# A windowed-attention block: second norm without GpSimd scaling, groups of eight, outputs fourteen steps behind

## The chip, the cores and the metric

The kernel runs on one core of a Trainium2 chip. The metric is the device time of one execution in microseconds (us); lower is better. TensorE (PE) multiplies matrices, VectorE (DVE), ScalarE (ACT) and GpSimd (POOL) work element by element, and SyncE (SP) issues most of the DMAs.

## What is computed

The input x is 8 x 128 x 128 pixels with 32 channels, float32. A block of shifted-window attention (windows of 4 x 4, four heads, cosine similarity, a position bias) comes first, then an MLP, each with a layer norm behind it and a residual sum:

```
a = shifted_window_attention(x, ...)
x = x + layernorm(a, norm1_g, norm1_b)
h = gelu(x @ fc1_w.T + fc1_b) @ fc2_w.T + fc2_b      # 32 -> 128 -> 32 channels
x = x + layernorm(h, norm2_g, norm2_b)               # (h - mean) / sqrt(var + 1e-5) * g + b
```

## The kernel before

A short setup of some 27 us prepares weights, vectors of one value per channel (`chan`) and the position bias. Then two loops follow one another, each with 64 steps of 128 partitions x 512 float32 (256 KB). The partitions are four groups of 32 channels, the columns are pixels. The first loop, the attention, ends near 815 us; it writes its result x1 to DRAM (`x1_scratch`). The second loop, the MLP, reads x1 again and writes y.

All engines run fully unrolled lists of instructions in the order of the program and wait on semaphores. In the MLP loop each engine has a function that says what it does at step t; t runs past 63 so that late stages can finish. With s the step that is worked on, at step t:

- SP (`mlp_loads`, L574): loads x1 of s = t + MLP_LEAD (4) into the ring `m_x` of 18 buffers (L584), having waited until the addition of step s-18 is done; if a group is due, stores its roots to DRAM (L594); stores y of s = t-11 (L598) after y_ready.
- PE (`mlp_pe`, L601): first product of s = t, 32 to 128 channels, into a ring of three PSUM pairs (L612); second product of s = t-1 into one PSUM bank (L620); the fold of s = t-2 (L629), which sums the squares per pixel into the rows of the group's variance bank.
- ScalarE (`mlp_act`, L634): Gelu of s = t in two halves (L641); Square of s = t-1 (L646); if a group is due, a table load (L653), Ln of the variances (L655) and Exp with the factor -0.5 (L658), which gives 1/sqrt. The next Gelu then needs its own table again, which is loaded automatically (listed under L641).
- DVE (`mlp_dve`, L660): copies the second product out of PSUM, adding the bias, into the ring `m_f` of 18 (L664); multiplies `m_f` of s = t-10 (MLP_LAG) with its roots `m_r` into `m_t` (L670); transposes the sum of s = t-11 into Y in four pieces (L677).
- GpSimd (`mlp_pool`, L682): issues the DMA that reads the roots of s = t-8 (ROOT_LAG) from DRAM and spreads them over the channels into `m_r`, a ring of three (L690); it waits for the group's root store and until the product of step s-3 is done; then for s = t-10 multiplies `m_t` by the gain and adds the shift into `m_z` (L697) and adds x1 (L701), which gives `m_y`.

The mean needs no step of its own: the weights and bias of the second product are centred in setup. The roots of six steps (GROUP) are made together. A group is due at t = 6m+7 (`roots_due`, L568); the last, of four steps, at t = 65. So ten groups are due while Gelus still come.

Of the kernel before, what the change touches and what calls it, by code (L numbers as in the profile page):

```python
# [23 lines left out]
ALU = mybir.AluOpType  # L24
# [5 lines left out]
WS, SS = 4, 8  # L30
# [11 lines left out]
MLP_UNROLL = 18  # L42
GROUP = 6
MLP_LAG = 10
MLP_LEAD = 4
ROOT_LAG = 8
# [65 lines left out]
def window_block(nc, inputs, packed, place, out):  # L112
    ctx = ExitStack()
    with ctx:
# [24 lines left out]
        proj_b, fc2_b = sb("proj_b", [128, 1]), sb("fc2_b", [128, 1])  # L139
        ls_in, ls = sb("ls_in", [HEADS, 1]), sb("ls", [128, 1])  # L140
# [35 lines left out]
        def mlp_buf(n):  # L176
# [6 lines left out]
        m_x, m_f = sb("m_x", [128, MLP_UNROLL, COLS]), mlp_buf(MLP_UNROLL)  # L183
        hid = mlp_buf(2 * GROUPS)
        m_sq, m_r, m_t = mlp_buf(2), mlp_buf(3), mlp_buf(2)
        m_z = mlp_buf(1)[:, 0, :]
# [15 lines left out]
            m_in0 m_in1 m_in2 m_in3 m_in4 m_in5 sp_passed h_ready gelu_done f_ready f_copied msq_ready fold_done log_done root_ready  # L202
            root_out0 root_out1 root_out2 r_in0 r_in1 r_in2 pool_passed mt_done mz_done my_done y_ready y_out0 y_out1""".split()
# [307 lines left out]
        def attn_pool(eng, k, v):  # L511
# [52 lines left out]
        def group_of(k, v, lag):  # L564

            return MLP_UNROLL // GROUP * k + (v - lag) // GROUP

        def roots_due(t, v):  # L568

            if isinstance(t, int) and t >= STEPS:  # L570
                return t == STEPS + 1
            return v % GROUP == 1 and on(t, 2)

        def mlp_loads(eng, k, v):  # L574
            t = MLP_UNROLL * k + v
            if on(t, -MLP_LEAD):
                if isinstance(t, int) and t == -MLP_LEAD:
# [3 lines left out]
                wait(eng, "my_done", t + MLP_LEAD + 1 - MLP_UNROLL)  # L581
                eng.sem_inc(S["sp_passed"], 1)
                wait(eng, "h_ready", 2 * (t + MLP_LEAD + 1 - 6))
                eng.dma_start(m_x[:, (v + MLP_LEAD) % MLP_UNROLL, :],  # L584
                              x1_dram[bass.ds(t + MLP_LEAD, 1)].rearrange("o p n -> (o p) n")
                              ).then_inc(S[f"m_in{(v + MLP_LEAD) % 6}"], 16)
            if roots_due(t, v):
                m = group_of(k, v, 2)
                q = (v - 2) // GROUP % 3
                wait(eng, "root_ready", m + 1)  # L590
                if isinstance(t, int):

                    wait(eng, "mt_done", GROUP * (m - 1))
                eng.dma_start(root_dram[q].rearrange("x (j n) -> j x n", n=128), root[:, q, :]).then_inc(S[f"root_out{q}"], 16)  # L594
            if on(t, MLP_LAG + 1):
                u = (v - MLP_LAG - 1) % 2
                wait(eng, "y_ready", t - MLP_LAG)
                eng.dma_start(y_steps[bass.ds(t - MLP_LAG - 1, 1)].rearrange("o p f -> (o p) f"), Y[:, u, :]  # L598
                              ).then_inc(S[f"y_out{u}"], 16)

        def mlp_pe(eng, k, v):  # L601
            t = MLP_UNROLL * k + v
            if on(t, 0):
                wait(eng, f"m_in{v % 6}", 16 * (3 * k + v // 6 + 1))
                for p in range(2):
                    if isinstance(t, int) and t == 0 and p == 1:
# [4 lines left out]
                    for g in (2 * p, 2 * p + 1):  # L611
                        mm = nc.tensor.matmul(h_pair(2 * v + p)[:, g % 2, :], w1[32 * g:32 * g + 32, :],  # L612
                                              m_x[32 * g:32 * g + 32, v % MLP_UNROLL, :], start=True, stop=True)
                    mm.then_inc(S["h_ready"], 1)
            if on(t, 1):

                wait(eng, "gelu_done", 2 * t)
                wait(eng, "f_copied", t - 1)
                for g in range(GROUPS):
                    mm = nc.tensor.matmul(f_bank[32 * g:32 * g + 32, :], w2[:, :], hid[:, 4 * ((v - 1) % 2) + g, :],  # L620
                                          start=True, stop=True, skip_group_check=True)
                mm.then_inc(S["f_ready"], 1)
            if on(t, 2):

                n = (v - 2) % GROUP
                wait(eng, "msq_ready", t - 1)
                wait(eng, "log_done", group_of(k, v, 2))
                for j in range(4):
                    mm = nc.tensor.matmul(var_bank[32 * j:32 * j + 32, :], cst["c_fold"][:, 32 * n:32 * n + 32],  # L629
                                          m_sq[:, v % 2, j * 128:(j + 1) * 128], start=(n == 0), stop=True,  # L630
# [3 lines left out]
        def mlp_act(eng, k, v):  # L634
            t = MLP_UNROLL * k + v
            if on(t, 0):
                for p in range(2):
                    wait(eng, "h_ready", 2 * t + p + 1)
                    wait(eng, "f_ready", t - 1)
                    first = 4 * (v % 2) + 2 * p  # L640
                    nc.scalar.activation(hid[:, first:first + 2, :], h_pair(2 * v + p), ACT.Gelu, bias=fc1_b[:, 0:1]  # L641
                                         ).then_inc(S["gelu_done"], 1)
            if on(t, 1):
                wait(eng, "f_copied", t)
                wait(eng, "fold_done", t - 2)
                nc.scalar.activation(m_sq[:, (v - 1) % 2, :], m_f[:, (v - 1) % MLP_UNROLL, :], ACT.Square  # L646
                                     ).then_inc(S["msq_ready"], 1)
            if roots_due(t, v):

                m = group_of(k, v, 2)  # L650
                q = (v - 2) // GROUP % 3
                last = isinstance(t, int) and t >= STEPS
                nc.scalar.preload_act_table_set("natural_log_exp_and_others")  # L653
                wait(eng, "fold_done", STEPS if last else GROUP * (m + 1))
                nc.scalar.activation(log_var[:, :], var_bank, ACT.Ln, bias=ln_eps[:, 0:1]).then_inc(S["log_done"], 1)  # L655
                wait(eng, "log_done", m + 1)
                wait(eng, f"root_out{q}", 16 * (k + (v - 2) // MLP_UNROLL))
                nc.scalar.activation(root[:, q, :], log_var[:, :], ACT.Exp, scale=-0.5).then_inc(S["root_ready"], 1)  # L658

        def mlp_dve(eng, k, v):  # L660
            t = MLP_UNROLL * k + v
            if on(t, 1):
                wait(eng, "f_ready", t)
                nc.vector.tensor_scalar(m_f[:, (v - 1) % MLP_UNROLL, :], f_bank, fc2_b[:, 0:1], None, ALU.add  # L664
                                        ).then_inc(S["f_copied"], 1)
            if on(t, MLP_LAG):
                w = (v - MLP_LAG) % 3
                wait(eng, f"r_in{w}", 16 * (MLP_UNROLL // 3 * k + (v - MLP_LAG) // 3 + 1))
                wait(eng, "mz_done", t - MLP_LAG - 1)
                nc.vector.tensor_tensor(m_t[:, (v - MLP_LAG) % 2, :], m_f[:, (v - MLP_LAG) % MLP_UNROLL, :], m_r[:, w, :],  # L670
                                        ALU.mult).then_inc(S["mt_done"], 1)
            if on(t, MLP_LAG + 1):
                u = (v - MLP_LAG - 1) % 2
                wait(eng, "my_done", t - MLP_LAG)
                wait(eng, f"y_out{u}", 16 * pair(k, v, MLP_LAG + 1, MLP_UNROLL))
                for i in range(TILES):
                    last = nc.vector.transpose(  # L677
                        Y[:, u, i * 128:(i + 1) * 128],
                        m_y[:, u, i * 128:(i + 1) * 128].rearrange("p (w s r) -> p s r w", s=WS, r=WS))
                last.then_inc(S["y_ready"], 1)  # L680

        def mlp_pool(eng, k, v):  # L682
            t = MLP_UNROLL * k + v
            if on(t, ROOT_LAG):
                lag = ROOT_LAG
                q, n, w = (v - lag) // GROUP % 3, (v - lag) % GROUP, (v - lag) % 3
                wait(eng, f"root_out{q}", 16 * (k + (v - lag) // MLP_UNROLL + 1))
                wait(eng, "mt_done", t - lag - 2)
                rows = root_dram[q, GROUPS * n:GROUPS * n + GROUPS, :]
                eng.dma_start(m_r[:, w, :],  # L690
                              rows.unsqueeze(1).broadcast_to([GROUPS, C, COLS])).then_inc(S[f"r_in{w}"], 16)
            if on(t, MLP_LAG):
                u = (v - MLP_LAG) % 2
                wait(eng, "mt_done", t - MLP_LAG + 1)
                wait(eng, "my_done", t - MLP_LAG)
# [3 lines left out]
                wait(eng, "mz_done", t - MLP_LAG + 1)  # L699
                wait(eng, "y_ready", t - MLP_LAG - 1)  # L700
                nc.gpsimd.tensor_tensor(m_y[:, u, :], m_z, m_x[:, (v - MLP_LAG) % MLP_UNROLL, :], ALU.add  # L701
# [172 lines left out]
```

## Time and profile before

| | us |
|---|---|
| median of three runs | 1093.18 (1084.83 to 1096.35) |
| the profiled execution | 1088.28 |
| its span, first to last instruction | 1086.4 |

Busy time over the span: PE 959.6 (88%), DVE 894.3 (82%), GpSimd 838.6 (77%), ScalarE 723.7 (67%). The mean granted clock of PE is 0.948 of full speed. These shares are means over both loops; for the MLP the views are taken from its own stretch, 815 us to the end.

How to read the rows: a line of the timeline gives the start, the duration, the engine, the line of the kernel, the operation, what it writes and reads, how many instructions are merged, and in brackets the idle time before it with what ended it. SPq and POOLq are the sequencers that issue DMAs. In the list of waits each row names who waited for whom, the total, the number of times and the longest. Releasers are inferred from semaphores.

### The profile page before, as it was taken

How to read it: one execution, taken by the hardware profiler on the slowest of the kernel's cores; microseconds unless marked ns; L12 is line 12 of the kernel's file. 1: busy time of each engine (PE TensorE's matmuls, PEld its weight loads, DVE VectorE, ACT ScalarE, POOL GpSimd, SP SyncE). 2: the span in 40 equal slices, each digit the busy share in tenths (PEclk: the TensorE clock that was granted, in tenths of full speed). 3: DMA queues.
4: the chain of work that ended last, by engine and by line, in shares of the span. 5: the costliest groups of instructions: out<-in, count | busy, mean ns of one | idle time of the engine just before them, and what ended most of it. 6: DMA issues, size and time to landing. Idle time of an engine off the chain costs nothing.

```text
span 1086.4 us, 30059 instructions
## 1 busy us (share of the span) xinstructions
PE 959.6 (88%) x11162; PEld 495.4 (46%) x11162; DVE 894.3 (82%) x1897; ACT 723.7 (67%) x1073; POOL 838.6 (77%) x1097
## 2 busy tenths in 40 slices
PE   2899999999999999999999999999848889887860
PEld 1455555555555555555555555555523222222210
DVE  1699999999999999999999999999851577776766
ACT  0566666666766666666666666666537989888860
POOL 4588888888888888888888888888830477677777
PEclk9999999999999999999999999999987988889875
DMA  5222222222222222222222222222113567777654
GB/s 46 51 48 80 61 66 68 75 63 64 82 61 63 71 74 62 65 82 61 65 66 78 62 66 74 68 64 73 42 40 117 167 204 220 217 224 219 201 171 155
DMA packets 80532, 104.19 MB, mean 96 GB/s; under 512 B 33764, under 2 KB 35204, under 8 KB 80388
## 3 DMA queue, kind: packets, MB, share of 16 engines
q1 hardware_dynamic: 62420, 85.37, 27.7%
q0 software_dynamic: 17584, 16.90, 5.5%
q8 instruction: 90, 1.47, 0.6%
q14 instruction: 54, 0.44, 0.1%
q10 hardware_dynamic: 384, 0.00, 0.0%
HBM read 51.04 MB, written 34.28 MB: 79 GB/s over the span
## 4 chain that ended last, share of the span: by engine, by line
PE 49%; DVE 12%; issue 12%; ACT 11%; DMA 8%; POOL 6%; SPq 1%; POOLq 0%; DVEq 0%; ACTq 0%
PE bank L274 14%; DMA placed<-root_scratch 8%; PE bank L339 6%; PE bank L331 6%; PE bank L294 6%; PE bank L317 5%; PE bank L324 5%; DVE PT L407 4%; ACT r_a L394 4%; DVE smax L456 4%; ACT r_a L396 4%; POOL m_y L701 3%; PE bank L612 2%; POOL placed L697 2%; PE bank L620 1%
## 5 line engine op out<-in xcount | busy, mean ns | idle before, releaser
L541 POOL TENSOR_SCALAR placed<-kn,const_sb 128x512 f32<-128x512 f32 x512 | 343.0, 692 | 7.9 <-DVE kn L498 7.9
L274 PE MATMUL bank<-placed,PT 128*32 128x144 f32 x4096 | 152.6, 289 | 22.1 <-DVE PT L407 6.0
L519 POOL TENSOR_TENSOR o_sum<-OT 128x256 f32<-128x256 f32 x128 | 94.0, 734 | 99.9 <-DVE OT L439 99.9
L274 PEld LDWEIGHTS bank<-placed,PT 128*32 128x32 f32 x4096 | 116.4, 110 | 86.3 <-issue 59.8
L641 ACT ACTIVATE placed<-bank,fc_b 128x1024 f32<-128x1024 f32 x128 | 135.4, 1114 | 13.3 <-PE bank L612 13.0
L294 PEld LDWEIGHTS bank<-placed,qm 128*32 128x32 f32 x4096 | 104.0, 109 | 80.1 <-issue 80.1
L294 PE MATMUL bank<-placed,qm 128*32 128x128 f32 x4096 | 138.4, 276 | 0.0
L612 PE MATMUL bank<-m_x,w 32*128 32x512 f32 x512 | 111.7, 732 | 17.8 <-DMA m_x<-x_scratch 9.3
L530 POOL TENSOR_SCALAR qm<-qn,rows_scale 128x512 f32<-128x512 f32 x128 | 88.2, 701 | 26.6 <-DVE qn L486 23.1
L664 DVE TENSOR_SCALAR placed<-bank,fc_b 128x512 f32<-128x512 f32 x64 | 46.5, 727 | 65.8 <-PE bank L620 65.8
L428 DVE TENSOR_TENSOR On<-bank,rdenm 128x256 f32<-128x256 f32 x256 | 94.4, 408 | 2.3
L439 DVE STREAM_TRANSPOSE OT<-On 128x512 f32<-128x512 f32 x128 | 91.1, 711 | 4.4
L385 ACT ACTIVATE r_k<-bank,norm_bias 128x512 f32<-128x512 f32 x64 | 44.0, 688 | 74.7 <-PE bank L331 74.7
L462 DVE TENSOR_TENSOR P<-bank,smax 128x512 f32<-128x512 f32 x128 | 88.5, 691 | 4.4
L620 PE MATMUL bank<-placed,w 128*32 128x512 f32 x512 | 77.9, 683 | 12.8 <-DVE placed L664 12.6
L373 ACT ACTIVATE r_q<-bank,norm_bias 128x512 f32<-128x512 f32 x64 | 44.0, 688 | 67.7 <-PE bank L317 67.6
L690 POOL DMA_DIRECT2D placed<-root_scratch x64 | 44.9, 701 | 57.2 <-DMA root_scratch<-root 57.2
L407 DVE STREAM_TRANSPOSE PT<-P 128x512 f32<-128x512 f32 x128 | 87.9, 687 | 0.7 <-ACT P L350 0.5
L456 DVE TENSOR_REDUCE smax<-bank 128x32 f32<-128x512 f32 x128 | 87.0, 680 | 0.0
L701 POOL TENSOR_TENSOR m_y<-placed,m_x 128x512 f32<-128x512 f32 x64 | 81.7, 1277 | 5.7
L554 POOL TENSOR_TENSOR x<-ln_z,xT 128x512 f32<-128x512 f32 x64 | 81.5, 1273 | 5.3
L350 ACT ACTIVATE P<-P 128x512 f32<-128x512 f32 x128 | 79.2, 619 | 7.4 <-DVE P L462 7.4
(106 smaller groups left out, 1890.3 us busy)
## 6 DMA issues: line engine op xcount, KB each, us to landing
X<-x SPq DMA_DIRECT2D x64, 256.0 KB, 2.8
placed<-v_sb SPq DMA_DIRECT2D x512, 32.0 KB, 2.0
x_scratch<-x SPq DMA_DIRECT2D x64, 256.0 KB, 2.2
m_x<-x_scratch SPq DMA_DIRECT2D x64, 256.0 KB, 4.4
placed<-root_scratch POOLq DMA_DIRECT2D x64, 256.0 KB, 6.1
y<-Y SPq DMA_DIRECT2D x64, 256.0 KB, 4.3
root_scratch<-root SPq DMA_DIRECT2D x11, 64.0 KB
const_sb<-constants SPq DMA_DIRECT2D x1, 639.5 KB
```

The costliest lines, as they stand in the source:

```text
L274: mm = nc.tensor.matmul(bank[32 * g:32 * g + 32, 6 + n // 2, (n % 2) * VW:(n % 2 + 1) * VW], PT[:, st * 128 + g * 32:st * 128 + g * 32 + 3 ...
L294: mm = nc.tensor.matmul(s_ps[half][32 * jw:32 * jw + 32, cols(n)], qm[:, u, w, :, :].rearrange("p b n -> p (b n)"), kblk[:, u, w, :], star ...
L407: nc.vector.transpose(PT[:, cols], P[:, cols]).then_inc(S["pt_ready"], 1)
L428: last = nc.vector.tensor_tensor(On[:, half, n * 256:(n + 1) * 256].rearrange("p (n h d) -> p n h d", n=2, d=HD), bank[:, 6 + n, 0:2 * VW] ...
L439: nc.vector.transpose(OT[:, half, :], On[:, half, :]).then_inc(S["ot_ready"], 1)
L456: nc.vector.tensor_reduce(smax[:, half, :], s_ps[half].rearrange("p (c m) -> p c m", m=N), AX_X, ALU.max).then_inc(S["max_done"], 1)
L519: nc.gpsimd.tensor_tensor(o_sum[:, half * 256:(half + 1) * 256].rearrange("p (w n) -> p w n", n=N), o[:, 0], o[:, 1], ALU.add).then_inc(S[ ...
L541: last = nc.gpsimd.tensor_scalar(kblk[:, v % 2, :, j * N:(j + 1) * N], kn[:, v % 2, :].rearrange("p (w m) -> p w m", m=N), cst["c_mask_row ...
L612: mm = nc.tensor.matmul(h_pair(2 * v + p)[:, g % 2, :], w1[32 * g:32 * g + 32, :], m_x[32 * g:32 * g + 32, v % MLP_UNROLL, :], start=True, ...
L620: mm = nc.tensor.matmul(f_bank[32 * g:32 * g + 32, :], w2[:, :], hid[:, 4 * ((v - 1) % 2) + g, :], start=True, stop=True, skip_group_check ...
L641: nc.scalar.activation(hid[:, first:first + 2, :], h_pair(2 * v + p), ACT.Gelu, bias=fc1_b[:, 0:1]).then_inc(S["gelu_done"], 1)
L701: nc.gpsimd.tensor_tensor(m_y[:, u, :], m_z, m_x[:, (v - MLP_LAG) % MLP_UNROLL, :], ALU.add).then_inc(S["my_done"], 1)
```

## The change

The gain and the shift of the second norm leave GpSimd. The gain goes into DVE's product, now a `scalar_tensor_tensor` (m_f times gain times root). The shift goes into x1: the attention adds B1 + B2 (`x1_shift`) where it added B1, and `fc1_b` loses fc1_w times B2, so that the Gelu sees the same value. GpSimd only adds `m_t` and `m_x`. Groups have eight steps: the fold matrix gets eight blocks, a group is due at t = 8m+9, and there are eight full groups, the last due at t = 65. MLP_LAG goes from 10 to 14, ROOT_LAG from 8 to 12, MLP_LEAD from 4 to 3. The rings `m_x`, `m_f` (18) and `m_r` (3) stay. Step functions take t alone.

```diff
-MLP_UNROLL = 18
-GROUP = 6
-MLP_LAG = 10
-MLP_LEAD = 4
-ROOT_LAG = 8
+F_RING, X_RING = 18, 18
+GROUP = 8
+MLP_LAG = 14
+MLP_LEAD = 3
+ROOT_LAG = 12
...
-                nc.gpsimd.tensor_scalar(ln_z[:, :], ln_t[:, :], chan[:, G1:G1 + 1], chan[:, B1:B1 + 1],
+                nc.gpsimd.tensor_scalar(ln_z[:, :], ln_t[:, :], chan[:, G1:G1 + 1], x1_shift[:, 0:1],
...
+        def group_due(t):
+
+            s = t - 2
+            return s // GROUP if 0 <= s < STEPS and (s % GROUP == GROUP - 1 or s == STEPS - 1) else None
+
+        def mlp_loads(eng, t):
+            s = t + MLP_LEAD
+            if 0 <= s < STEPS:
...
+                wait(eng, "my_done", s + 1 - X_RING)
+                wait(eng, "h_ready", 2 * (s - 5))
+                eng.dma_start(m_x[:, s % X_RING, :], x1_dram[bass.ds(s, 1)].rearrange("o p n -> (o p) n")
+                              ).then_inc(S[f"m_in{s % 6}"], 16)
+            m = group_due(t)
+            if m is not None:
                 wait(eng, "root_ready", m + 1)
...
+                wait(eng, "mt_done", GROUP * (m - 2))
+                eng.dma_start(root_dram[m % 3].rearrange("x (j n) -> j x n", n=128), root[:, m % 3, :]
+                              ).then_inc(S[f"root_out{m % 3}"], 16)
+            s = t - MLP_LAG - 1
+            if 0 <= s < STEPS:
+                wait(eng, "y_ready", s + 1)
...
+            s = t - MLP_LAG
+            if 0 <= s < STEPS:
+                wait(eng, f"r_in{s % 3}", 16 * (s // 3 + 1))
+                wait(eng, "my_done", s - 1)
+                nc.vector.scalar_tensor_tensor(m_t[:, s % 2, :], m_f[:, s % F_RING, :], chan[:, G2:G2 + 1],
+                                               m_r[:, s % 3, :], ALU.mult, ALU.mult).then_inc(S["mt_done"], 1)
...
-                carrier(eng)
-                nc.gpsimd.tensor_scalar(m_z, m_t[:, u, :], chan[:, G2:G2 + 1], chan[:, B2:B2 + 1],
-                                        ALU.mult, ALU.add).then_inc(S["mz_done"], 1)
...
+            s = t - MLP_LAG
+            if 0 <= s < STEPS:
+                wait(eng, "mt_done", s + 1)
+                wait(eng, "y_ready", s - 1)
+                nc.gpsimd.tensor_tensor(m_y[:, s % 2, :], m_t[:, s % 2, :], m_x[:, s % X_RING, :], ALU.add
                                         ).then_inc(S["my_done"], 1)
...
+            nc.tensor.matmul(bank[:, 1, 2:3], w_src[:, 3 * C:3 * C + HIDDEN], chan_in[:, B2:B2 + 1], **one)
...
+            nc.vector.tensor_tensor(x1_shift[:, :], bank[:, 0, B1:B1 + 1], chan[:, B2:B2 + 1], ALU.add)
+            nc.vector.tensor_tensor(fc1_b[:, :], fc1_b[:, :], bank[:, 1, 2:3], ALU.subtract)
```

## Rows read from the trace of the kernel before

**Rows 1.** By stretch: busy time of each engine, granted clock, DMA share, GB/s.

```profile
900.00:950.00 50.00, 43.04 (x336) 14.04 (x328) 36.22 (x83) 42.57 (x49) 35.69 (x41) 0.86 0.74 217
```

**Rows 2.** List of waits, 852 to 1046 us: total, times, longest.

```profile
POOL placed L690 <- DMA root_scratch<-root: 23.2, 9, 3.6
DVE placed L670 <- DMA placed<-root_scratch: 22.6, 22, 2.2
```

**Rows 3.** Timeline of ScalarE: Gelu pairs, and one pause between them.

```profile
847.98 2.12 ACT L641 ACTIVATE placed<-bank,fc_b 128x1024 f32<-128x1024 f32 x2
851.72 2.10 ACT L641 ACTIVATE placed<-bank,fc_b 128x1024 f32<-128x1024 f32 x2
...
928.45 1.28 ACT L653 ACT_TABLE_LOAD   x1
...
930.48 1.28 ACT L641 ACT_TABLE_LOAD   x1
931.77 2.12 ACT L641 ACTIVATE placed<-bank,fc_b 128x1024 f32<-128x1024 f32 x2
...
934.30 2.12 ACT L641 ACTIVATE placed<-bank,fc_b 128x1024 f32<-128x1024 f32 x2
...
939.30 2.12 ACT L641 ACTIVATE placed<-bank,fc_b 128x1024 f32<-128x1024 f32 x2 [0.94 <-PE bank L612]
...
1023.28 2.12 ACT L641 ACTIVATE placed<-bank,fc_b 128x1024 f32<-128x1024 f32 x2
1028.16 2.12 ACT L641 ACTIVATE placed<-bank,fc_b 128x1024 f32<-128x1024 f32 x2 [0.82 <-PE bank L612]
...
1046.60 2.12 ACT L641 ACTIVATE placed<-bank,fc_b 128x1024 f32<-128x1024 f32 x2
```

**Rows 4.** Chain of waits that ended last: start, duration, what.

```profile
921.47 7.57 DMA placed<-root_scratch
929.06 0.70 DVE placed L670
930.00 0.76 POOL placed L697
930.85 1.26 POOL m_y L701
```

**Rows 5.** DMA issues in 850-900, 1000-1046, 1046-1087: count, size, median us to landing.

```profile
placed<-root_scratch POOLq DMA_DIRECT2D x13, 256.0 KB, 6.5
...
placed<-root_scratch POOLq DMA_DIRECT2D x13, 256.0 KB, 5.9
...
placed<-root_scratch POOLq DMA_DIRECT2D x10, 256.0 KB, 5.6
```

**Rows 6.** Timeline of GpSimd: the additions of slot 64 and of the last.

```profile
1054.60 1.73 POOL L701 TENSOR_TENSOR m_y<-placed,m_x 128x512 f32<-128x512 f32 x1
...
1081.44 1.26 POOL L701 TENSOR_TENSOR m_y<-placed,m_x 128x512 f32<-128x512 f32 x1
```

**Rows 7.** Groups by line, 800 to 1060: count, busy, mean ns, idle before.

```profile
L701 POOL TENSOR_TENSOR m_y<-placed,m_x 128x512 f32<-128x512 f32 x56 | 71.7, 1279 | 5.0
...
L670 DVE TENSOR_TENSOR placed<-placed 128x512 f32<-128x512 f32 x57 | 51.8, 909 | 23.6 <-DMA placed<-root_scratch 23.3
...
L653 ACT ACT_TABLE_LOAD x11 | 14.1, 1283 | 0.2
```

**Rows 8.** Timeline of SP's queue: two loads of x1.

```profile
940.77 0.36 SPq L584 DMA_DIRECT2D m_x<-x_scratch  x1
...
943.67 0.37 SPq L584 DMA_DIRECT2D m_x<-x_scratch  x1
```

**Rows 9.** Line L584, the loads of x1, over the whole run.

```profile
DMA to landing us min/median/max: 2.6/4.4/7.3
```

**Rows 10.** Timeline of the setup: a small product, a small VectorE operation.

```profile
16.39 0.56 PE L750 MATMUL bank<-ls_in,const_sb 4*128 4x1 f32 x2
...
20.37 0.15 DVE L805 TENSOR_SCALAR ls<-bank 128x1 f32<-128x1 f32 x1
```

More of the change, by code:

```diff
@@ L605, in mlp_pe @@
+            s = t - MLP_LAG - 1
+            if 0 <= s < STEPS:
+                wait(eng, "y_ready", s + 1)
+                eng.dma_start(y_steps[bass.ds(s, 1)].rearrange("o p f -> (o p) f"), Y[:, s % 2, :]
+                              ).then_inc(S[f"y_out{s % 2}"], 16)
+        def mlp_pe(eng, t):
+            if t < STEPS:
+                wait(eng, f"m_in{t % 6}", 16 * (t // 6 + 1))
                 for p in range(2):
-                    if isinstance(t, int) and t == 0 and p == 1:
+                    if t == 0 and p == 1:
@@ L639, in mlp_act @@
                     wait(eng, "f_ready", t - 1)
-                    first = 4 * (v % 2) + 2 * p
-                    nc.scalar.activation(hid[:, first:first + 2, :], h_pair(2 * v + p), ACT.Gelu, bias=fc1_b[:, 0:1]
+                    first = 4 * (t % 2) + 2 * p
+                    nc.scalar.activation(hid[:, first:first + 2, :], h_pair(2 * t + p), ACT.Gelu, bias=fc1_b[:, 0:1]
                                          ).then_inc(S["gelu_done"], 1)
[L643 to L652, printed above, removed]
+            s = t - 1
+            if 0 <= s < STEPS:
+                wait(eng, "f_copied", s + 1)
+                wait(eng, "fold_done", s - 1)
+                nc.scalar.activation(m_sq[:, s % 2, :], m_f[:, s % F_RING, :], ACT.Square).then_inc(S["msq_ready"], 1)
+            m = group_due(t)
+            if m is not None:
@@ L653, in mlp_act @@
                 nc.scalar.preload_act_table_set("natural_log_exp_and_others")
-                wait(eng, "fold_done", STEPS if last else GROUP * (m + 1))
+                wait(eng, "fold_done", min(GROUP * (m + 1), STEPS))
                 nc.scalar.activation(log_var[:, :], var_bank, ACT.Ln, bias=ln_eps[:, 0:1]).then_inc(S["log_done"], 1)
                 wait(eng, "log_done", m + 1)
-                wait(eng, f"root_out{q}", 16 * (k + (v - 2) // MLP_UNROLL))
-                nc.scalar.activation(root[:, q, :], log_var[:, :], ACT.Exp, scale=-0.5).then_inc(S["root_ready"], 1)
@@ L660, in mlp_dve @@
[L660 to L664, printed above, removed]
-                                        ).then_inc(S["f_copied"], 1)
[L666 to L675, printed above, removed]
+                wait(eng, f"root_out{m % 3}", 16 * (m // 3))
@@ L736, in _ @@
             schedule(sp, lambda k, v: attn_loads(sp, k, v), ATTN_UNROLL, 4)
-            for first in range(-MLP_LEAD, 0):
-                mlp_loads(sp, -1, MLP_UNROLL + first)
-            schedule(sp, lambda k, v: mlp_loads(sp, k, v), MLP_UNROLL, MLP_LAG + 2)
+            for t in range(-MLP_LEAD, STEPS + MLP_LAG + 1):
+                mlp_loads(sp, t)
             for u in range(2):
@@ L771, in _ @@
             schedule(pe, lambda k, v: attn_pe(pe, k, v), ATTN_UNROLL, 3)
-            schedule(pe, lambda k, v: mlp_pe(pe, k, v), MLP_UNROLL, 2)
+            for t in range(STEPS + 2):
+                mlp_pe(pe, t)
         @block.scalar
@@ L786, in _ @@
             schedule(act, lambda k, v: attn_act(act, k, v), ATTN_UNROLL, 3)
-            schedule(act, lambda k, v: mlp_act(act, k, v), MLP_UNROLL, 2)
+            for t in range(STEPS + 2):
+                mlp_act(act, t)
         @block.vector
@@ L849, in _ @@
             schedule(dve, lambda k, v: attn_dve(dve, k, v), ATTN_UNROLL, 4)
-            schedule(dve, lambda k, v: mlp_dve(dve, k, v), MLP_UNROLL, MLP_LAG + 2)
+            for t in range(STEPS + MLP_LAG + 1):
+                mlp_dve(dve, t)
         @block.gpsimd
@@ L856, in _ @@
             schedule(pool, lambda k, v: attn_pool(pool, k, v), ATTN_UNROLL, 3)
-            schedule(pool, lambda k, v: mlp_pool(pool, k, v), MLP_UNROLL, MLP_LAG + 2)
+            for t in range(STEPS + MLP_LAG):
+                mlp_pool(pool, t)
 def kernel(**inputs):
```

116 lines of the change are left out of this document (45 added, 71 removed).

## The prediction

> **What bounds it.** The change touches only the second loop, the MLP, from about 815 us to the end of the span. Times are us from the span's start; "step t" is one turn of that loop, in which every engine does its share for a different step. I read the table by stretch first, then the waits of this loop, ScalarE's order of time, the chain of waits, and the landings of the DMAs.
>
> In a middle stretch no engine is full: PE is busy 43 of 50 us, ScalarE 43, DVE 36, GpSimd 36, with a granted clock of 0.86 [rows 1]. So the bound is a cycle of waits. The waits name two candidates, both at the normalization: DVE's product L670 waits 22.6 us for the broadcast of the root from DRAM, and GpSimd waits 23.2 us, nine times, for the root's store [rows 2].
>
> ScalarE shows the pace. With nothing in the way one pair of Gelu follows the other after 2.53 us (931.77 to 934.30). Once in six steps the pair gives way to a pause: table load 928.45, Ln, Exp, table load 930.48, next Gelu 931.77, so 3.32 us [rows 3]. It happens at t=7, 13 to 61: ten times while steps still come. Behind each pause the third pair is late (934.30 to 939.30 instead of 2.53). Nine such gaps, from 847.98-851.72 to 1023.28-1028.16, lie between 2.51 and 5.07 and have a mean of 4.20, so 1.67 us over the pace [rows 3]. PE stood still in the pause, and the stretch's clock of 0.86 [rows 1] says that part of it ran at 1.2 and not 2.4 GHz; I take the lateness as part of a pause's price: 3.32 + 1.67 = 5.0 us.
>
> The rest is the broadcast's loop. m_r has three buffers, so from one product to the third after it run: landing, L670, L697, L701, next issue. In the chain of waits the load issued at 921.47 takes 7.57, the product starts 929.06, the scaling 930.00, the addition 930.85 and takes 1.26 [rows 4]. The next load can go at 932.11, 3.07 us behind the landing. Median landings of the four stretches of the steady part are 6.5, 6.7, 6.2 and 5.9 (first and last in [rows 5]), mean 6.3: (6.3 + 3.07) / 3 = 3.12 us a step, 0.59 over ScalarE's pace. The turn of the loop that holds a pause hides this, so 3 of 6 steps pay: 27 in nine groups, 16.0 us.
>
> Check: from the Gelu of t=10 (851.72) to the addition of slot 64 (1054.60 [rows 6]) pass 202.9 us. 54 x 2.53 = 136.6, nine pauses 29.9, their lateness 15.0, the loop 16.0: 197.5. The 5.4 left is one passage from a Gelu to its slot's addition. The model holds, so I use it for after.
>
> **The change.** *Pauses.* Groups of eight: due at t=9, 17 to 57, seven instead of ten in the run (64 steps make eight full groups; the last falls behind the last Gelu, as before). Saved: 3 x 5.0 = 15.0. Bounds: lateness from 0 to 2.5 each, so 10 to 18. The rows show no time between a load's 1.28 us and what follows it [rows 3, 7]. The Trainium skill, page "ScalarE: Activation LUTs", section "What ACT_TABLE_LOAD costs", adds a drain of some 1.38 us to each switch; by that three pauses would be worth 8.3 more (an estimate from that page), and the forecast would be 1072. The trace disagrees, so its 3.32 stands.
>
> *Scaling.* L697 goes (64 x 0.76); its gain goes into x1_shift and fc1_b in setup. Only what lies in the loop counts: 930.85 - 930.00 = 0.85 [rows 4]. The product becomes a scalar_tensor_tensor with the same two SBUF inputs: not shown. Below: L670 alone, 0.70 [rows 4]; above: its mean of 0.91, stretched where GpSimd's addition lies beside it [rows 7]. I take 0.75, nearest the first, since the addition now starts directly behind the product and is over (1.28 [rows 7]) before DVE is through its output transposes and next copy. The loop's rest is 3.07 - 0.85 + 0.05 = 2.27, so (6.3 + 2.27) / 3 = 2.86, 0.33 over the pace. After a pause three steps are free; the other five of eight pay: 1 before the first pause with outputs, 5 x 5, 3 of the last six: 29 x 0.33 = 9.5, against 16.0. Bounds: 0, and 21.9 with the longest landing in the chain (7.57).
>
> *Lags.* Outputs begin at slot 14. Four more Gelu pairs without outputs: 851.72 + 4 x 2.53 = 861.8. From there to slot 64's addition: 50 x 2.53 = 126.5, six pauses 19.9 and 10.0, loop 9.5, passage 5.4 - 0.85: 170.4, so 1032.2 instead of 1054.60. Then 13 additions instead of 9 are left, the tail. Before, they took 26.84 (1054.60 to 1081.44 [rows 6]), 2.98 each; by the loop with this stretch's landing of 5.6 [rows 5], (5.6 + 3.07) / 3 = 2.89. After: (5.6 + 2.27) / 3 + 0.09 = 2.71, times 13 = 35.3. Last addition 1067.5 instead of 1081.44: 13.9 earlier. Bounds of a tail step: 2.53 and 2.98, so 33 to 39.
>
> *Root.* Its store is issued at SP's slot 8m+9 and its first broadcast at 8m+12, three slots, against one before. So the 23.2 us of GpSimd's wait [rows 2] end; I cost that at nothing, as it lay under ScalarE's pause and the late products, when DVE had nothing to multiply. Without that cover 2.6 us each. The added guards (additions two groups old) are long past.
>
> *x1 three ahead.* SP waits for y_ready before it loads the next x1. Now the load for step s leaves about when it left for s+1: 940.77 and 943.67 come 6.5 and 4.4 us behind the Gelus of 934.30 and 939.30 [rows 3, 8]. So landing and first product have four steps. 4.4 + 4.4 (median [rows 9]) = 8.8 fits in 10.1; 6.5 + 7.3 doesn't. I cost it at nothing, since pauses lie in half of the windows, and price it as a rival. Behind a late x1 queue PE's second products, so DVE's copy and every output.
>
> *Setup.* One more small fp32 product on PE (two instructions, 0.56 together) and two small DVE operations of 0.15 with a wait [rows 10]: +0.8; bounds 0 and 2. The attention is as it was.
>
> **Sum.** -13.9 + 0.8 = -13.1. The profiled execution took 1088.28 (span 1086.4), so it becomes 1075.2. It lies 4.9 under the median of the runs, 1093.18; carried to that: 1080.1.
>
> **Rivals.** (a) *The landing grows.* The same bytes move in less time. For it: 6.5 and 5.9 in the steady part, 5.6 in the emptier tail [rows 5]; against: no clear order within the steady stretches. At 7.0, and 6.3 in the tail: 29 x 0.56 - 9.5 = +6.7 and 13 x 0.23 = +3.0: 1090. The Trainium skill, "DMA: Bandwidth & Descriptors", section "Latency and other measured facts", says that memory latency goes from 0.2 to 2 us at high load; 1.8 more would make it 1097 by an estimate from that page.
>
> (b) *The steps don't get shorter.* If the pauses lie under something slower, a step stays at 3.66 (1046.60 + 2.53 - 851.72 over 54 [rows 3]) and only the tail grows: 861.8 + 50 x 3.66 = 1044.8 against 1049.1 is -4.3, tail +8.5, passage and setup 0: +4, 1097. Against it: the groups follow one another as the pauses plus the loop say.
>
> (c) *x1 late, the other side.* One mechanism: four steps must hold 6.5 us and the landing. From a landing of 6.7 in the steps without pause (13.2 / 4 = 3.3, 0.44 over my 2.86, 29 times) the gain is gone; from 8.2 it is slower by 1%: 1104. Against it: median 4.4, longest 7.3 [rows 9], and the list of waits of this stretch has none for x1.
>
> (d) *More than that.* The loop's waits vanish, 9.5 less: 1070.6.
>
> **Chances.** Forecast 0.50 (its own range 1073 to 1089), (a) 0.15, (b) 0.11, (c) 0.09, (d) 0.15. About 1% is what a measurement here can tell from no change, so faster means under 1082.2: three quarters of the forecast, (d) and a little of (a): 0.55. Slower by over 1%: two thirds of (c) and a trace of (b): 0.07. The rest, 0.38, within. Range 1064 to 1098: from (d) with the upper bound of the pauses to (b).
>
> **What would show it.** Seven table loads to Ln before the last Gelu; third pairs as late as before; Gelu pairs outside pauses at 2.5 to 2.9; no GpSimd wait for the root's store; L670's successor near 0.75 and still waiting for the broadcast, but less; last Gelu near 1025 and 13 further additions about 2.7 apart. Wrong if x1 landings end PE's idle time, if broadcasts land at 7 or more, or if Gelus stay 3.6 apart on average.

## The result and the profile after

After takes 1084.94 us (median of 14 runs) where before takes 1092.16 (median of 14): ratio 0.9945, interval 0.992 to 0.997. That is 6 us less (3.3 to 8.7), a little under half of the 13.1 forecast. It lies inside the range. It is less than the 1% below which the prediction spoke of no change, though the interval leaves no change out. The span of the profiled execution is 1079.8 instead of 1086.4.

In the MLP, ScalarE's timeline of after shows one whole pause, the third pair behind another, and the first and last Gelu. The answer to [rows 3]:

```profile
824.46 3.12 ACT L632 ACTIVATE placed<-bank,fc_b 128x1024 f32<-128x1024 f32 x3 [8.79 <-PE bank L602]
...
904.77 1.28 ACT L641 ACT_TABLE_LOAD   x1
...
908.09 2.12 ACT L632 ACTIVATE placed<-bank,fc_b 128x1024 f32<-128x1024 f32 x2
910.62 2.12 ACT L632 ACTIVATE placed<-bank,fc_b 128x1024 f32<-128x1024 f32 x2
913.13 2.13 ACT L632 ACTIVATE placed<-bank,fc_b 128x1024 f32<-128x1024 f32 x2
...
918.35 2.12 ACT L632 ACTIVATE placed<-bank,fc_b 128x1024 f32<-128x1024 f32 x2
923.26 2.12 ACT L632 ACTIVATE placed<-bank,fc_b 128x1024 f32<-128x1024 f32 x2 [1.95 <-PE bank L602]
...
1021.61 2.12 ACT L632 ACTIVATE placed<-bank,fc_b 128x1024 f32<-128x1024 f32 x2
1026.47 2.12 ACT L632 ACTIVATE placed<-bank,fc_b 128x1024 f32<-128x1024 f32 x2 [0.80 <-PE bank L602]
...
1034.87 2.12 ACT L632 ACTIVATE placed<-bank,fc_b 128x1024 f32<-128x1024 f32 x2 [0.70 <-PE bank L602]
```

The pause is as before (904.77 to 908.09, 3.32 us). Behind this one the third pair is not late (2.51), but it is behind the other six, 3.72 to 5.06, as at 1026.47 (4.86). The mean of the seven is 4.06, where before had 4.20. There too TensorE ran at 1.2 and not 2.4 GHz for a part of the time: from 1016 to 1028 the granted clock is 0.72, and the eight instructions of the second product take 1.94 us at 1022.25 and 1.07 at 1026.35.

Between the pauses time is lost as well: the pair of 923.26 comes 4.91 after its predecessor, and ScalarE waited 1.95 of that for the first product. TensorE's timeline says why that product was late:

```profile
916.93 1.19 PE L602 MATMUL bank<-m_x,w 32*128 32x512 f32 x8
922.09 1.14 PE L602 MATMUL bank<-m_x,w 32*128 32x512 f32 x8 [2.75 <-DMA m_x<-x_scratch]
```

PE stood 2.75 us for x1. The waits of after, 852 to 1046, answer to [rows 2] (total, times, longest):

```profile
POOL placed L676 <- DMA root_scratch<-root: 39.5, 1, 39.5
PEld bank L602 <- DMA m_x<-x_scratch: 27.2, 20, 3.0
DVE placed L658 <- DMA placed<-root_scratch: 26.1, 26, 2.2
PE bank L602 <- DMA m_x<-x_scratch: 21.8, 19, 2.8
```

GpSimd's wait for the root's store is down to the first fill. The product's wait for the broadcast has not shrunk but grown, 22.6 to 26.1, and PE now waits 21.8 us for x1, for which the list of before has no row. The landings of the DMAs have grown as well. First before, then after, each from 862 to 1030 (issues, size, median us to landing):

```profile
placed<-root_scratch POOLq DMA_DIRECT2D x45, 256.0 KB, 6.3
y<-Y SPq DMA_DIRECT2D x45, 256.0 KB, 4.3
m_x<-x_scratch SPq DMA_DIRECT2D x45, 256.0 KB, 4.7
```

```profile
placed<-root_scratch POOLq DMA_DIRECT2D x46, 256.0 KB, 7.3
m_x<-x_scratch SPq DMA_DIRECT2D x46, 256.0 KB, 6.1
y<-Y SPq DMA_DIRECT2D x45, 256.0 KB, 5.1
```

All three kinds land later: +1.0, +1.4, +0.8. One thing that changed is when they are issued. Near 920 us, in the sequencers' timelines, before:

```profile
920.35 0.34 SPq L598 DMA_DIRECT2D y<-Y  x1
920.79 0.36 SPq L584 DMA_DIRECT2D m_x<-x_scratch  x1
...
921.47 0.70 POOL L690 DMA_DIRECT2D placed<-root_scratch  x1
```

and after:

```profile
920.04 0.34 SPq L589 DMA_DIRECT2D y<-Y  x1
920.48 0.38 SPq L578 DMA_DIRECT2D m_x<-x_scratch  x1
...
920.09 0.69 POOL L676 DMA_DIRECT2D placed<-root_scratch  x1
```

Before, scaling and addition held the broadcast back: it went 1.12 us behind the y store and 0.68 behind the x1 load. After, all three leave within 0.45 us. Over the steps from 865 to 1030 these are also the medians: 1.12 and 0.68 before; after, the y store leaves 0.13 ahead of the broadcast and the x1 load 0.30 behind it.

The single costs came as said. The product is 749 ns, and GpSimd's additions of slot 64 and of the last step answer to [rows 6]:

```profile
L658 DVE SCALAR_TENSOR_TENSOR placed<-placed,chan 128x512 f32<-128x512 f32 x58 | 43.4, 749 | 30.1 <-DMA placed<-root_scratch 30.0
```

```profile
1040.09 1.27 POOL L683 TENSOR_TENSOR m_y<-placed,m_x 128x512 f32<-128x512 f32 x1 [0.52 <-DVE placed L658]
...
1074.76 1.27 POOL L683 TENSOR_TENSOR m_y<-placed,m_x 128x512 f32<-128x512 f32 x1 [0.63 <-DVE placed L658]
```

From the first Gelu to the last addition pass 250.3 us; before it was 261.5 (819.95 to 1081.44).

### The profile page after: what moved, and what is told of

It is laid out like the page before. It is cut to its first block, busy times and chain, and to the rows that moved or that the text cites. A ratio compares the mean times of both kernels' runs of the same rounds, so it can differ in the third digit from the quotient of the medians.

```text
span 1079.8 us, 29896 instructions
## 1 busy us (share of the span) xinstructions
PE 943.7 (87%) x11164; PEld 490.3 (45%) x11164; DVE 892.2 (83%) x1899; ACT 713.3 (66%) x1061; POOL 788.9 (73%) x1033
## 4 chain that ended last, share of the span: by engine, by line
PE 47%; DVE 15%; ACT 13%; issue 10%; DMA 10%; POOL 2%; SPq 1%; DVEq 0%; POOLq 0%; ACTq 0%
PE bank L274 14%; DMA placed<-root_scratch 7%; PE bank L339 6%; PE bank L331 6%; PE bank L294 6%; DVE PT L407 4%; ACT r_a L394 4%; DVE smax L456 4%; PE bank L317 4%; ACT r_a L396 4%; PE bank L324 4%; ACT placed L632 3%; PE bank L602 2%; DMA m_x<-x_scratch 2%; PE bank L611 1%
## 5 line engine op out<-in xcount | busy, mean ns | idle before, releaser
L602 PE MATMUL bank<-m_x,w 32*128 32x512 f32 x512 | 96.8, 710 | 36.4 <-DMA m_x<-x_scratch 31.1
L448 DVE STREAM_TRANSPOSE xT<-X 128x128 f32<-128x128 f32 x256 | 83.5, 367 | 0.0
L394 ACT ACTIVATE r_a<-bank,ln_eps 128x512 f32<-128x512 f32 x64 | 44.1, 689 | 59.2 <-PE bank L339 59.2
```

What stands on the lines that cost most here:

```text
L602: mm = nc.tensor.matmul(h_pair(2 * t + p)[:, g % 2, :], w1[32 * g:32 * g + 32, :], m_x[32 * g:32 * g + 32, t % X_RING, :], start=True, sto ...
```

## The experiments

Every edit is against after, every ratio against before, with its 95% interval; us saved are one minus the ratio times the median of before in the same runs (1090.1 to 1091.3). Landings are medians from 862 to 1030 in the order broadcast, x1, y; waits are from 852 to 1046.

### The two halves of the change

```diff
-GROUP = 8
-MLP_LAG = 14
-MLP_LEAD = 3
-ROOT_LAG = 12
+GROUP = 6
+MLP_LAG = 10
+MLP_LEAD = 4
+ROOT_LAG = 8
```

> Only the scaling moved: groups of six, lags 10 and 8, x1 four ahead as before. By the prediction's terms: loop 27 x (3.12 - 2.86) = -7, passage -0.9, tail 9 x (2.98 - 2.71) = -2.4, setup +0.8: -9.5, ratio 0.991. Theory L: the broadcast's landing grows and gives most of it back: -3 or less, ratio 0.997 or more. If the start of the MLP is what is late (theory S, the shift's instructions in setup and attention), first Gelu is near 824 instead of 820.

Measured: 0.9940 (0.9917 to 0.9964), 6.5 us saved. The broadcast is issued as in after, 0.13 behind y and 0.30 ahead of x1 (medians). The landings lie between those of before and after, and PE has no wait for x1:

```profile
placed<-root_scratch POOLq DMA_DIRECT2D x48, 256.0 KB, 6.8
m_x<-x_scratch SPq DMA_DIRECT2D x47, 256.0 KB, 5.3
```

```diff
-                nc.vector.scalar_tensor_tensor(m_t[:, s % 2, :], m_f[:, s % F_RING, :], chan[:, G2:G2 + 1],
-                                               m_r[:, s % 3, :], ALU.mult, ALU.mult).then_inc(S["mt_done"], 1)
+                nc.vector.tensor_tensor(m_t[:, s % 2, :], m_f[:, s % F_RING, :], m_r[:, s % 3, :],
+                                        ALU.mult).then_inc(S["mt_done"], 1)
...
+                nc.gpsimd.tensor_scalar(m_z, m_t[:, s % 2, :], chan[:, G2:G2 + 1], chan[:, B2:B2 + 1],
+                                        ALU.mult, ALU.add).then_inc(S["mz_done"], 1)
```

> Groups of eight, lags 14 and 12 and x1 three ahead, but the scaling stays on GpSimd as in the kernel before, and no instruction for the shift. By the prediction's terms: pauses -15.0, loop 29 x 0.59 = 17.1 instead of 16.0, tail 13 x 2.98 instead of 9 x 2.98 = +11.9: -2, ratio 0.998. Theory D (the three transfers of a step, loads of x1 and roots and the store of y, land later as steps get shorter, and that takes the place of whatever wait is removed): the three pauses give back under 8, ratio 1.000 to 1.008, with waits for x1 of 10 us or more in the list.

Measured: 0.9936 (0.9906 to 0.9966), 7.0 saved; landings 6.6, 4.8, 5.0. With x1 three ahead PE waits for it although its landing is nearly that of before (4.7):

```profile
PE bank L602 <- DMA m_x<-x_scratch: 11.8, 10, 2.9
```

The first half falls short of the 9.5 expected; the second, groups and lags alone, brings 5 more than the 2 expected. Why is not separated: GpSimd's wait for the root's store, costed at nothing, ends in it too, and DVE's products take 0.76 on the mean where before has 0.90 (862 to 1030). Each half alone brings what both bring together (6.0, interval 3.3 to 8.7). Their sum, 13.5 (about 9.3 to 17.7, from the two intervals), is near the forecast's 13.1: the gains are there one at a time, but they don't add.

### Where the landings come from

A useless scaling of a constant tile, 0.76 us, between the addition and the next broadcast's issue puts that issue back to nearly where it was; a store of half of each y takes bytes away and leaves the order of issues.

```diff
+                wait(eng, "mz_done", s)
+                nc.gpsimd.tensor_scalar(m_z, cst_in, chan[:, G2:G2 + 1], chan[:, B2:B2 + 1], ALU.mult, ALU.add
+                                        ).then_inc(S["mz_done"], 1)
```

> The changed kernel with a useless GpSimd scaling of one 128x512 tile (0.77 us) between each addition and the next broadcast's issue. It puts the issue about where it stood in e6, behind the y store and level with the x1 load, and makes the loop of the root buffers 0.77 longer. Theory B (the landings grew because without the scaling the broadcast is issued 0.13 us behind the y store and 0.30 us ahead of the x1 load in nearly every step, so the three transfers meet): landings in 862 to 1030 fall to 6.7 or less for the broadcast and 5.2 or less for x1, and the time is within 3 us of the changed kernel (ratio 0.992 to 0.997). If the landings belong to the changed kernel for another reason: they stay at 7.2 to 7.6 and 5.8 to 6.4 and the time is 6 to 11 us longer (0.77 / 3 for 29 to 42 steps): ratio 1.000 or more.

```diff
-                eng.dma_start(y_steps[bass.ds(s, 1)].rearrange("o p f -> (o p) f"), Y[:, s % 2, :]
+                eng.dma_start(y_steps[bass.ds(s, 1)].rearrange("o p f -> (o p) f")[:, 0:256], Y[:, s % 2, 0:256]
```

> The changed kernel storing only half of the columns of each y (the other half of the output is left out): 128 KB less of some 790 KB per step. Theory D: landings fall (x1 from 6.1 to 5.2 or less, broadcast from 7.3 to 6.6 or less in 862 to 1030), waits for x1 fall under 10, and first to last Gelu gets 4 to 8 shorter. If the landings have another cause: within 2 of 210.4.

The late issue gives 0.9953 (0.9931 to 0.9976), the half store 0.9909 (0.9883 to 0.9934). Landings, the late issue first:

```profile
m_x<-x_scratch SPq DMA_DIRECT2D x45, 256.0 KB, 5.4
placed<-root_scratch POOLq DMA_DIRECT2D x45, 256.0 KB, 6.7
y<-Y SPq DMA_DIRECT2D x44, 256.0 KB, 4.9
```

```profile
placed<-root_scratch POOLq DMA_DIRECT2D x46, 256.0 KB, 7.6
m_x<-x_scratch SPq DMA_DIRECT2D x46, 256.0 KB, 5.8
y<-Y SPq DMA_DIRECT2D x45, 128.0 KB, 4.7
```

With the broadcast issued 0.90 behind y and 0.47 behind x1 (medians), it lands in 6.7 instead of 7.3 and x1 in 5.4 instead of 6.1, and 0.76 us of useless work in each step costs about 1 us in all, less than the intervals tell apart. So moving the issue takes back 0.6 of the broadcast's 1.0, half of x1's 1.4 (5.4 misses the 5.2 that was set for it) and 0.2 of y's 0.8. With fewer bytes (180 GB/s instead of 219 in this stretch) the broadcast lands no sooner and x1 0.3 sooner. The half store's profile has 215.0 us from the first to the last Gelu, which neither expectation allows. It also leaves the packets as many as they were (26089 against 26613), so it speaks against the bytes and not against the packets.

All sixteen profiles agree on the place. In the nine with the issue as in after, 0.12 to 0.13 behind y and 0.30 to 0.31 ahead of x1, the broadcast lands in 6.8 to 7.7. In the six with the issue 0.6 or more from the y store, behind it or ahead, it lands in 6.3 to 6.7. (With four root buffers, below, the issue is 0.10 ahead of y and lands in 6.7.) The place of the issue thus makes about half or more of the broadcast's longer landing. The rest goes with the groups and lags (6.8 with the scaling's half alone, 7.3 with both); why is open.

### The price of a pause

```diff
-                nc.scalar.preload_act_table_set("natural_log_exp_and_others")
...
-                nc.scalar.activation(log_var[:, :], var_bank, ACT.Ln, bias=ln_eps[:, 0:1]).then_inc(S["log_done"], 1)
+                nc.scalar.copy(log_var[:, :], var_bank).then_inc(S["log_done"], 1)
...
-                nc.scalar.activation(root[:, m % 3, :], log_var[:, :], ACT.Exp, scale=-0.5).then_inc(S["root_ready"], 1)
+                nc.scalar.copy(root[:, m % 3, :], log_var[:, :]).then_inc(S["root_ready"], 1)
```

> The changed kernel with Ln and Exp replaced by copies of the same tiles, so that no table is loaded in the run of the MLP: a pause is 0.7 us instead of 3.32 and has no clock drop behind it (the roots are wrong numbers). If a pause is worth its 5.0 us as the prediction had it: seven pauses in the run of Gelus, 25 to 30 us less from the first Gelu to the last (210.4). Theory D: the transfers are the bound by then, and 15 or less comes back, with waits for x1 and for the broadcast well over 21.8 and 26.1.

Measured: 0.9787 (0.9753 to 0.9821), 23.2 saved, 17.2 more than after. Over seven pauses that is 2.5 each (1.8 to 3.1 by the intervals), where two table loads alone are 2.57 [rows 7]. In its profile the Gelus take 200.0 us from first to last, 10.4 less, where 25 to 30 were expected if a pause is worth 5.0. The time of the pauses doesn't all come back, and the waits for the transfers grow:

```profile
DVE placed L657 <- DMA placed<-root_scratch: 33.0, 24, 3.8
PE bank L602 <- DMA m_x<-x_scratch: 32.9, 26, 3.1
```

Against after (26.1 and 21.8), the transfers take a good part of what ScalarE no longer needs.

### The shift in the setup

No shift at all (no extra product, no two DVE operations, no x1_shift), then the shift computed in setup and not added in the attention:

```diff
-                nc.gpsimd.tensor_scalar(ln_z[:, :], ln_t[:, :], chan[:, G1:G1 + 1], x1_shift[:, 0:1],
+                nc.gpsimd.tensor_scalar(ln_z[:, :], ln_t[:, :], chan[:, G1:G1 + 1], chan[:, B1:B1 + 1],
```

> The changed kernel without the shift of the second norm: no x1_shift, no extra product, no correction of fc1_b; setup and attention as before (the output lacks that shift). Theory S (those instructions make the MLP start 4.5 us late): first Gelu at about 820 instead of 824.46, time 4 us under the changed kernel, ratio 0.990. If only the 0.7 us of setup is theirs and the rest is how the attention's end falls: ratio 0.994, first Gelu anywhere from 820 to 825.

> The changed kernel with all of the setup for the shift, but the attention adds the old shift again (the output lacks the shift of the second norm). If it is the operand in the attention's scaling that makes the MLP start late: first Gelu at about 821 instead of 824.5. If it is the setup's instructions, which put the engines of the attention into another phase: first Gelu at 824 to 825 as in the changed kernel.

Measured: 0.9922 (0.9894 to 0.9950) and 0.9938 (0.9913 to 0.9964). Both intervals hold after's 0.9945. The first Gelu came at 820.5 and 823.2. In the twelve profiles with the shift in use, after's among them, it lies between 819.1 and 824.9; without any shift at 820.0 (before), 820.5 and 821.5. The means are 822.3 and 820.7. So after's 824.46 is mostly the spread of single executions.

### One loop deeper

x1 one step further ahead, then a fourth root buffer:

```diff
-F_RING, X_RING = 18, 18
-MLP_LEAD = 3
+F_RING, X_RING = 18, 19
+MLP_LEAD = 4
```

> The changed kernel with the x1 load four ahead again and a ring of 19 buffers for it; nothing else. Theory X (the load three ahead is what the steady part lost): TensorE's waits for x1 (21.8 us of L602 between 852 and 1046 in the changed kernel) fall under 5, and first to last Gelu, 210.4 us there, gets 5 to 7 shorter: about 0.989 of the kernel before. Theory L (the landings grew because the same bytes move in less time, and the loop of the three root buffers is the bound): the waits for x1 fall too, but the product's wait for the broadcast (26.1) grows by as much, first to last Gelu is at most 2 shorter: about 0.993.

```diff
-ROOT_LAG = 12
+ROOT_LAG = 11
-        m_sq, m_r, m_t = mlp_buf(2), mlp_buf(3), mlp_buf(2)
+        m_sq, m_r, m_t = mlp_buf(2), mlp_buf(4), mlp_buf(2)
...
-                wait(eng, "mt_done", s - 2)
+                wait(eng, "mt_done", s - 3)
```

> The changed kernel with four buffers for the spread roots and their load three slots ahead of the addition (ROOT_LAG 11) instead of two. Theory L: the product's wait for the broadcast (26.1 us) falls under 8, first to last Gelu (210.4) is 5 or more shorter, and the last 13 additions take under 30 instead of 34.7: about 0.984 of before. Theory X: the steady part stays within 2 us since x1 takes over as the releaser, and only the tail gains about 6: about 0.989.

Measured: 0.9922 (0.9893 to 0.9952) and 0.9974 (0.9947 to 1.0001); the second misses both of its theories. x1 further ahead has no wait for x1 left, and its profile has 207.1 us from the first to the last Gelu instead of 210.4, between the two theories; by the times its gain over after, 2.5 us, can't be told from none. With four root buffers the waits for the broadcast are gone, and two others stand in their place:

```profile
POOL placed L676 <- DMA root_scratch<-root: 64.4, 7, 39.6
...
DVE Y L665 <- DMA y<-Y: 26.6, 22, 3.4
```

The broadcast, one slot earlier, meets the root's store (24.8 us over six groups), and DVE waits for one of the two y buffers.

### The broadcast issued ahead of the addition

With the outputs a slot later, the issue that waits for the product of step s stands ahead of the addition of step s. First that alone, then with x1 four ahead (and y in the attention's input tile), then, as an edit of the second, with four y buffers:

```diff
-F_RING, X_RING = 18, 18
-MLP_LAG = 14
+F_RING, X_RING = 18, 19
+MLP_LAG = 15
```

> The changed kernel with MLP_LAG 15 and 19 buffers for x1: in each slot GpSimd now issues the broadcast as soon as the product has freed the buffer and adds afterwards. So the broadcast leaves some 1.2 us ahead of the y store and the x1 load, and the addition (1.27) is out of the loop of the root buffers. Theory B: landings of 6.7 or less and 5.2 or less, the product's wait for the broadcast (26.1) falls under 10, first to last Gelu (210.4) is 6 or more shorter, one more slot in the tail: ratio 0.988 or less. Otherwise: the wait falls by the shorter loop alone, landings stay over 7 and about 6, waits for x1 (21.8) grow: ratio 0.991 to 0.996.

```diff
-F_RING, X_RING = 18, 18
-MLP_LAG = 14
-MLP_LEAD = 3
+F_RING, X_RING = 18, 20
+MLP_LAG = 15
+MLP_LEAD = 4
...
-        Y = sb("Y", [128, 2, COLS])
+        Y = X
```

> As e11, with x1 loaded four ahead (20 buffers; the output tile Y takes the place of the attention's input tile to make room). Theory B: no wait for x1 and few for the broadcast are left, so the Gelus go at their own pace outside the pauses: first to last Gelu 198 to 203, ratio 0.982 to 0.986. Otherwise within 2 us of e11.

```diff
-        Y = X
+        Yt = [X[:, 0, :], X[:, 1, :], P[:, 0:512], P[:, 512:1024]]
...
-                wait(eng, f"y_out{s % 2}", 16 * (s // 2))
+                wait(eng, f"y_out{s % 4}", 16 * (s // 4))
```

> As e12, with four buffers for y on its way out instead of two (two tiles that the attention no longer needs are added). In e11 and e12 the waits for the broadcast were gone and the time was not: DVE then waited 21 to 23 us for the store of y two steps back. Theory Y (each of the three transfers closes a loop of its own, and the one that is shortest of buffers sets the step): the wait for y vanishes, first to last Gelu falls from 216.0 in e12 to 205 or less, the tail's 13 additions from 38.8 to 34 or less: ratio 0.988 or less. Theory T (the transfers themselves are the bound, whatever waits for them): another wait takes its place, first to last Gelu stays within 3 us of e12.

Measured: 1.0024 (1.0004 to 1.0045), 1.0047 (1.0026 to 1.0068), 0.9948 (0.9928 to 0.9968). Landings in the first are 6.3, 5.3 and 5.2, and no wait for the broadcast is in the list; DVE waits 21.7 us for y there and PE 19.9 for x1; in the second DVE waits 22.8 for y. Both miss what was expected. The third has no wait for y and is still no faster than after. Its timeline of GpSimd and then of DVE:

```profile
917.98 0.69 POOL L676 DMA_DIRECT2D placed<-root_scratch  x1 [1.10 <-DVE placed L658]
918.69 1.28 POOL L683 TENSOR_TENSOR m_y<-placed,m_x 128x512 f32<-128x512 f32 x1
```

```profile
918.50 0.71 DVE L652 TENSOR_SCALAR placed<-bank,fc_b 128x512 f32<-128x512 f32 x1
919.13 1.41 DVE L658 SCALAR_TENSOR_TENSOR placed<-placed,chan 128x512 f32<-128x512 f32 x1
920.46 1.21 DVE L665 STREAM_TRANSPOSE P<-m_y 128x128 f32<-128x128 f32 x4
921.59 0.71 DVE L652 TENSOR_SCALAR placed<-bank,fc_b 128x512 f32<-128x512 f32 x1
```

The addition starts 0.69 us later, behind the issue, and so runs beside DVE's next product, which takes 1.41 instead of 0.75. Copy, product and transposes then fill DVE in this step: 3.09 us (918.50 to 921.59), with no idle time between them. Most steps between two pauses take 3.07 to 3.11. The mean product from 862 to 1030 is 1255 ns in this kernel, 1007 in the first of the three.

### All loops deeper, the order of issue as in after

First x1 five ahead and four y buffers, then x1 four ahead, four y buffers, four root buffers and the outputs a slot later, so that the root's store keeps its three slots (ring of x1 and y buffers as in the first):

```diff
-F_RING, X_RING = 18, 18
-MLP_LEAD = 3
+F_RING, X_RING = 18, 20
+MLP_LEAD = 5
...
-        Y = sb("Y", [128, 2, COLS])
+        Yt = [X[:, 0, :], X[:, 1, :], P[:, 0:512], P[:, 512:1024]]
```

> The changed kernel with x1 loaded five ahead (20 buffers) and four buffers for y; broadcast and product as they are. Theory Y: the loop of the root buffers is left as the only bound, with its landing of about 7.3: first to last Gelu 204 to 207 instead of 210.4: ratio 0.989 to 0.991. Theory T: as the changed kernel, 0.994.

```diff
-MLP_LAG = 14
-MLP_LEAD = 3
+MLP_LAG = 15
+MLP_LEAD = 4
...
-        m_sq, m_r, m_t = mlp_buf(2), mlp_buf(3), mlp_buf(2)
+        m_sq, m_r, m_t = mlp_buf(2), mlp_buf(4), mlp_buf(2)
...
-                wait(eng, "mt_done", s - 2)
+                wait(eng, "mt_done", s - 3)
```

> All three loops get a buffer more: x1 four ahead (20 buffers), four root buffers with the broadcast issued three slots ahead of the addition (ROOT_LAG 12, MLP_LAG 15), four buffers for y. Theory Y: no wait for a transfer is left in the list beyond 5 us, the Gelus follow at 2.53 outside the pauses: first to last Gelu 195 to 200 (63 x 2.53 + 7 x 5.0 = 194), the tail's 13 additions under 30: ratio 0.975 to 0.981. Theory T: landings grow to 8 or more, first to last Gelu 205 or more: ratio 0.988 or more.

Measured: 0.9873 (0.9839 to 0.9907), 13.9 saved, and 0.9742 (0.9712 to 0.9773), 1062.15 us, 28.2 saved. The second beats both kernels. It has 200.0 us from the first to the last Gelu and 28.6 in the tail, as theory Y said, and a time a little under what it said; it waits more than the 5 us expected. Its landings and two of its waits:

```profile
placed<-root_scratch POOLq DMA_DIRECT2D x51, 256.0 KB, 7.7
m_x<-x_scratch SPq DMA_DIRECT2D x45, 256.0 KB, 7.0
```

```profile
DVE placed L658 <- DMA placed<-root_scratch: 10.0, 11, 2.3
...
PE bank L602 <- DMA m_x<-x_scratch: 4.7, 5, 2.2
```

Its landings are longer than after's and it moves 230 GB/s where after moves 219. With four root buffers the loop is (7.7 + 2.27) / 4 = 2.49 a step, under ScalarE's 2.53. So neither the landing as such nor the bytes are the limit of after: each transfer closes a loop through its own ring of buffers, and a ring that is deep enough makes a landing of 7 us nearly harmless. Before with the same rings was not run, so these 28.2 us are not the worth of the change.

## Why the prediction was right in direction and wrong in size

**Held.** The direction and the range. Seven table loads to Ln before the last Gelu. The product at 0.75, for the reason given: no addition lies beside it, and the longest of 48 takes 0.77. The pause on ScalarE's timeline: 3.32, and third pairs nearly as late as before. GpSimd's wait for the root's store is gone; what that was worth is not separated. The tail, 13 additions in 34.67 against 35.3, held in part by luck: I had a landing of 5.6 in it, and from 1040 to 1079 it was 6.2, which makes 2.91 a step by my sum and not the 2.67 that was measured. Two of my three signs of being wrong showed: PE's idle time ends with x1, and the broadcast lands at over 7.

**The step that failed: the landing stays 6.3.** I took 0.80 us out of the broadcast's loop and left its landing. But the loop's work was also what kept the broadcast's issue behind the y store and the x1 load. Now it coincides with them and lands in 7.3: (7.3 + 2.27) / 3 = 3.19 a step by my sum, where before had (6.3 + 3.07) / 3 = 3.12. I said that the product would wait less for the broadcast; it waits more, 26.1 instead of 22.6. The timeline gives the size. From the fifteenth Gelu (867.70) to the last (1034.87, where I had said near 1025) pass 167.2 us. Less 49 x 2.53, six pauses of 3.32 and their lateness (8.4 in all), 14.8 are left for the loop, with the waits for x1 in it. I had 9.5; before, counted the same way from 851.72 to 1046.60, has 15.9. So this term saved about 1 us and not 6.5. The passage from a Gelu to its slot's addition made up for a part: 2.7 where I had 4.55. Rival (a) named the size (7.0), from another cause, the same bytes in less time; the rate hardly changed (216 and 219 GB/s from 862 to 1030), the half store speaks against that cause and the late issue for the place.

**The second step that failed: x1 three ahead, at nothing.** My condition was that 6.5 or 4.4 us and the landing fit in 10.1. The median that I took for the landing, 4.4, is that of all loads; in the steady stretch it was 4.7. With the scaling left in place x1 landed in 4.8 and PE already waited 11.8 us for it: 6.5 + 4.8 doesn't fit. The coincidence then took the landing to 6.1, with which neither fits (12.6 and 10.5), and PE's waiting to 21.8. That is the mechanism of rival (c), at a landing under its threshold of 6.7, and it takes a part of the gain and not all: one step further ahead these waits are gone, and the time is 2.5 us less, within the intervals.

**A price that depends on the rest: 5.0 for a pause.** On ScalarE's timeline of after a pause still costs 3.32 + 1.53. But removing the tables of all seven saves 2.5 each, which makes 7.5 for three and not 15.0, and without pauses the broadcast and x1 are waited for more (33.0 and 32.9 us). I read this as their catching up while ScalarE pauses. With all rings deeper, 63 x 2.53 and seven pauses of 5.0 make 194 of the 200.0 us that were measured, so there the price fits. So it seems that the two terms I added, pauses and loop, pay for one another. What three pauses fewer brought in after alone was not run; groups and lags without the rest brought 5 more than my terms say.

**The start.** I costed the setup at 0.8; after's first Gelu is 4.5 later than before's. The runs on the shift don't show that it costs anything beyond their intervals, and twelve profiles with it spread over 5.8 us. How much of those 4.5 the shift makes stays open. Without them, from the first Gelu to the last addition, after gained 11.2 of the 13.9 that I forecast for the last addition; by the times it gained 6.0 of 13.1. That difference is within what single executions vary, so the ratios carry the verdict, and the sizes read from the one profile are estimates.

**Three side sums that don't come out.** The upper bound of the loop is 29 x 0.75 = 21.8 and not 21.9. Rival (a)'s 1097 leaves out the tail, with which it is 1105. (d) with the upper bound of the pauses is 1067.6, and the range begins at 1064. The forecast rests on none of them.

**What was not settled.** Why issues within 0.45 us of one another make each landing longer. Shown is that moving one of them does it; that this is a queueing in the DMA engines, by packets or otherwise, is only argued. Open too are the part of the landing that goes with the groups and lags, and how far the division of the missing time in the one profile of after holds for its other executions.

## What to carry to other kernels

When work is taken out of a loop that a DMA closes, see when the next issue will then fall beside the issues of the other queues: the removed work may have been their spacing. Before steps are made shorter, give each transfer its ring: the steps between issue and use, times the new step, must exceed the landing and the work between, for every transfer in the step, or the gain goes to the next shortest ring. And gains that were measured or priced one at a time, each under the other's cover, don't add: 6.5 and 7.0 made 6.0 together, while three deeper rings at once brought 22 more, where one step more for x1 alone brought 2.5, not clear of nothing, and a fourth root buffer alone brought no gain.

## What the runs showed of the hardware

Two 256 KB transfers landed 0.6 to 0.7 us sooner when one issue came 0.8 us later (6.7 and 5.4 against 7.3 and 6.1). With 18% fewer bytes moved per second they landed in 7.6 and 5.8.

A DVE product with two SBUF inputs that starts during a GpSimd addition takes longer, 1.41 us instead of 0.75 in the case shown. The product of 919.13 ended at 920.54, 0.57 behind the addition's end at 919.97. From 862 to 1032 there are 37 such products of 48 in that kernel and 23 of 46 in before, and each ends 0.54 to 0.62 behind the addition; in after there is none. The Trainium skill, "SBUF — State Buffer", section "SBUF: two separate sides", says that such an operation and a GpSimd operation reading SBUF exclude one another and that the later waits; the trace agrees, and the order of issue and addition on GpSimd decides whether they meet.
